# A software-pipelined transformer stream on one core: its loop written out, and another order of each engine's work in a step

## What was changed

The two nested loops of the stream become plain Python loops, so that all 48 bodies of the six layers are written out and every wait is on a constant; the drain bodies stay as they were. Work for which the looped form needed a runtime condition now asks for `l > 0`. Beside that, the order of stages inside a step changes, on all four engines:

| engine | order in a step before | order after |
|---|---|---|
| TensorE | scores, q/k transposes, value product, value projection, q/k projection, p transposes, output product | scores, value product, q/k transposes, p transposes, q/k projection, output product, value projection |
| ScalarE | qkT, oT, rn, v copy, exp, square, xs_hi | rn, oT, qkT, xs_hi, exp, v copy, square |
| VectorE | residual, mask and max, own, crossed, sum of squares, 1/sum, p copy | residual, 1/sum, mask and max, sum of squares, p copy, own, crossed |
| GpSimd | xs_lo (stage 3), p scaling, rot scaling (stage 7), clamp, rot sum | rot scaling (stage 8), rot sum, p scaling, clamp, xs_lo (stage 2) |

The feed-forward's products on TensorE now stand next to the projections, except the variance (ahead of the scores, step 3 instead of 2) and gate 2 (between the two groups of transposes); gate 0 moves from step 6 to 4. The reciprocal on VectorE moves from stage 11 to 12. The centring product of step 0 stands last in its step.

```diff
--- before.py
+++ after.py
@@ -935,15 +935,9 @@
             def body(l, q):
                 for k in range(BODY):
                     emit(l, q, k)
-            body(0, 0)
-            body(0, 1)
-            with eng.Fori(0, LAYERS - 1) as l:
-                with eng.Fori(2, QUADS) as q:
+            for l in range(LAYERS):
+                for q in range(QUADS):
                     body(l, q)
-                body(l + 1, 0)
-                body(l + 1, 1)
-            with eng.Fori(2, QUADS) as q:
-                body(LAYERS - 1, q)
             body(LAYERS - 1, QUADS)
             body(LAYERS - 1, QUADS + 1)
 
...
             def renew(self):
-                return self.layer_start(0) and not self.fixed
+                return self.layer_start(0) and self.l > 0
 
...
-                def v_gone():
-
-                    if not at.fixed or at.U + k - 10 < LAYERS * UNITS:
-                        pe.wait_ge(L["v"], at.P + (k - 8) // 2)
-                    elif k == 0:
-                        pe.wait_ge(L["z"], QUADS + at.F)
-                    else:
-                        gone, each, done = SHARED_AHEAD_OF_FFN[k]
-                        pe.wait_ge(Fm[gone], each * at.F + done)
-
...
-                if at.ffn(14):
-                    v_gone()
-                    pe.wait_ge(Fm["w2_in"], 32 * (at.lf + 1))
-                    pe.wait_ge(Fm["u"], 3 * at.F + 3)
-                    for c, (c0, m) in enumerate(FF_CHUNKS):
-                        last = nc.tensor.matmul(ffn_ps[:, :], w2[0:m, c, :], uf[0:m, c, :], start=(c == 0), stop=(c == 2))
-                    last.then_inc(Fm["y_mm"], 1)
+                if on(15):
+                    pe.wait_ge(L["pT"], n(15) + 1)
+                    pe.wait_ge(L["v"], at.pair(15) + 1)
+                    if at.again(15, 1):
+                        pe.wait_ge(L["oT"], n(15))
+                    if on(16) and (k - 16) % 4 == 3:
+                        pe.wait_ge(L["res"], at.batch(16) + 1)
+                    for h in range(G):
+                        rows = slice(h % 2 * DL, h % 2 * DL + DL)
+                        last = nc.tensor.matmul(oT_ps[rows, h // 2 * T:(h // 2 + 1) * T], v_sb[:, (k - 15) % 8, h, :], pTl[:, (k - 15) % 2, h, :], start=True, stop=True)
+                    last.then_inc(L["PV"], 1)
...
-                if at.ffn(6):
-                    v_gone()
-                    pe.wait_ge(Fm["w1_split"], at.lf + 1)
-                    pe.wait_ge(Fm["xn"], at.F + 1)
-                    gate(0)
-                if at.ffn(10):
-                    v_gone()
-                    value(0)
-                if on(15):
-                    pe.wait_ge(L["pT"], n(15) + 1)
-                    pe.wait_ge(L["v"], at.pair(15) + 1)
-                    if at.again(15, 1):
-                        pe.wait_ge(L["oT"], n(15))
-                    if on(16) and (k - 16) % UB == UB - 1:
-                        pe.wait_ge(L["res"], at.batch(16) + 1)
+                if at.ffn(8):
+                    if at.values_at(7):
+                        pe.wait_ge(L["v"], at.P + 0)
+                    else:
+                        pe.wait_ge(Fm["gate"], 3 * at.F + 2)
+                    gate(2)
+                if on(13):
+                    pe.wait_ge(L["pn"], n(13) + 1)
+                    if at.again(13, 1):
+                        pe.wait_ge(L["pT"], n(13))
                     for h in range(G):
-                        rows = slice(h % 2 * DL, h % 2 * DL + DL)
-                        last = nc.tensor.matmul(oT_ps[rows, h // 2 * T:(h // 2 + 1) * T], v_sb[:, (k - 15) % 8, h, :], pTl[:, (k - 15) % 2, h, :], start=True, stop=True)
-                    last.then_inc(L["PV"], 1)
-                if on(9) and k % 2 == 1:
-                    if at.ffn(15):
-                        pe.wait_ge(L["z"], QUADS + at.F + 1)
-                    elif at.ffn(1, 3, 7, 9, 11, 13):
-                        gone, each, done = SHARED_AHEAD_OF_V[k]
-                        pe.wait_ge(Fm[gone], each * at.F + done)
-                    elif at.again(9, 2):
-                        pe.wait_ge(L["v"], at.pair(9))
-                    if at.renew() and k in (9, 11):
-                        pe.wait_ge(L["wqkv_split"], l * WEIGHT_GROUPS + UB + (k - 9) // 2 + 1)
-                    g = (k - 9) % UB
-                    split_product(v_ps[:, :], [x[:, (k - 9) // UB % 4, :] for x in xs], [w[:, 2, g * G * DL:(g + 2) * G * DL] for w in wqkv]).then_inc(L["proj"], 1)
-                if at.ffn(12):
-                    v_gone()
-                    value(2)
+                        last = nc.tensor.transpose(pT_ps[:, h * T:(h + 1) * T], p[:, (k - 13) % 4, h, :], ident[:, :])
+                    last.then_inc(L["T2"], 1)
                 if on(4):
                     if k % UB == 0:
                         pe.wait_ge(L["xs"], at.batch(4) + 1)
@@ -1141,30 +1121,22 @@
                     g = k % UB
                     split_product(banks[k % 2][:, :].rearrange("p (a n) -> p a n", a=2), [x[:, (k - 4) // UB % 4, :] for x in xs],
                                   [w[:, 0:2, g * G * DL:(g + 1) * G * DL] for w in wqkv]).then_inc(L["proj_qk"], 1)
-                if at.ffn(6):
-                    pe.wait_ge(Fm["gate"], 3 * at.F + 1)
-                    gate(1)
-                if at.ffn(8):
-                    v_gone()
-                    gate(2)
-                if on(13):
-                    pe.wait_ge(L["pn"], n(13) + 1)
-                    if at.again(13, 1):
-                        pe.wait_ge(L["pT"], n(13))
-                    for h in range(G):
-                        last = nc.tensor.transpose(pT_ps[:, h * T:(h + 1) * T], p[:, (k - 13) % 4, h, :], ident[:, :])
-                    last.then_inc(L["T2"], 1)
-                if at.ffn(0):
-                    v_gone()
-                    pe.wait_ge(L["res"], at.F * QUAD + QUAD)
-                    nc.tensor.matmul(ffn_ps.rearrange("p (a n) -> p a n", a=QUAD), centre_w[:, :], shifted(at.ffn_batch(), QUAD), start=True, stop=True).then_inc(Fm["centre"], 1)
-                if at.ffn(2):
-                    v_gone()
-                    pe.wait_ge(Fm["xsq"], at.F + 1)
-                    nc.tensor.matmul(ffn_ps[:, :], mean_w[:, :], xsq[:, :], start=True, stop=True).then_inc(Fm["var"], 1)
                 if at.ffn(10):
-                    pe.wait_ge(Fm["u"], 3 * at.F + 1)
-                    value(1)
...
+                if at.ffn(6):
+                    if at.values_at(5):
+                        pe.wait_ge(L["v"], at.P - 1)
+                    else:
+                        pe.wait_ge(Fm["gate"], 3 * at.F + 1)
+                    gate(1)
+                if at.ffn(10):
+                    pe.wait_ge(Fm["u"], 3 * at.F + 1)
+                    value(1)
+                if on(9) and k % 2 == 1:
+                    if at.ffn(1):
+                        pe.wait_ge(Fm["xcg"], at.F + 1)
+                    elif at.ffn(3):
+                        pe.wait_ge(Fm["rstd"], at.F + 1)
+                    elif at.ffn(5):
+                        pe.wait_ge(Fm["gate"], 3 * at.F + 1)
+                    elif at.ffn(7):
+                        pe.wait_ge(Fm["gate"], 3 * at.F + 2)
+                    elif at.ffn(9):
+                        pe.wait_ge(Fm["gate"], 3 * at.F + 3)
+                    elif at.ffn(11):
+                        pe.wait_ge(Fm["u"], 3 * at.F + 2)
+                    elif at.ffn(13):
+                        pe.wait_ge(Fm["u"], 3 * at.F + 3)
+                    elif at.ffn(15):
+                        pe.wait_ge(L["z"], QUADS + at.F + 1)
+                    elif at.again(9, 2):
+                        pe.wait_ge(L["v"], at.pair(9))
+                    if at.renew() and k in (9, 11):
+                        pe.wait_ge(L["wqkv_split"], l * WEIGHT_GROUPS + UB + (k - 9) // 2 + 1)
+                    g = (k - 9) % UB
+                    split_product(v_ps[:, :], [x[:, (k - 9) // UB % 4, :] for x in xs], [w[:, 2, g * G * DL:(g + 2) * G * DL] for w in wqkv]).then_inc(L["proj"], 1)
+                if at.ffn(0):
+                    if at.values_at(-1):
+                        pe.wait_ge(L["v"], at.P - 4)
+                    else:
+                        pe.wait_ge(L["z"], QUADS + at.F)
+                    pe.wait_ge(L["res"], at.F * QUAD + QUAD)
+                    nc.tensor.matmul(ffn_ps.rearrange("p (a n) -> p a n", a=QUAD), centre_w[:, :], shifted(at.ffn_batch(), QUAD), start=True, stop=True).then_inc(Fm["centre"], 1)
+                if at.ffn(4):
+                    if at.values_at(3):
+                        pe.wait_ge(L["v"], at.P - 2)
+                    else:
+                        pe.wait_ge(Fm["rstd"], at.F + 1)
+                    pe.wait_ge(Fm["w1_split"], at.lf + 1)
+                    pe.wait_ge(Fm["xn"], at.F + 1)
+                    gate(0)
+                if at.ffn(12):
+                    if at.values_at(11):
+                        pe.wait_ge(L["v"], at.P + 2)
```

(174 more changed lines are left out.)

33 lines of the change are left out of this document (6 added, 27 removed).

## What the kernel has to compute

```python
def reference(x, ctx_2048, mask, ...):
    # part 1: one relative-position attention layer (8 heads), then one cross-attention layer, each with its residual
    # the stream: 6 layers of local attention (16 heads of 64, window 32) and a gated feed-forward, on x of (32, 128, 128)
    def attn_layer(x, Wqkv, qs, ksc, Wo):
        q, k, v = jnp.split(x @ Wqkv, 3, -1)              # heads: (b, 16, 128, 64)
        q, k = l2norm(q) * qs, l2norm(k) * ksc
        q = q * cos * scale + rotate_half(q) * sin * scale
        k = k * cos / scale + rotate_half(k) * sin / scale
        return local_attention(q, k, v) @ Wo               # banded softmax(8 q k^T) v
    def ffn_layer(x, g, bln, W1, b1, W2, b2):
        xn = layernorm(x) * g + bln
        a, gate = jnp.split(xn @ W1 + b1, 2, -1)           # 2 x 341 columns
        return a * gelu(gate) @ W2 + b2
    ...
    for l in range(6):
        x = attn_layer(shift_tokens(x), ...) + x
        x = ffn_layer(x, ...) + x
    return x
```

## Baseline

| | |
|---|---|
| time, median of 3 | 4423.99 us (4423.98 to 4425.69) |
| the profiled execution | 4425.53 us, span 4423.4 us |
| TensorE (PE) busy | 4139.7 us, 94% |
| VectorE (DVE) / ScalarE (ACT) / GpSimd (POOL) busy | 3504.4 us, 79% / 3332.6 us, 75% / 3073.5 us, 69% |
| part 1, 0 to 850 us | PE 705.5 us busy |
| 850 to 1000 us, first bodies without a loop | PE 148.8 us busy of 150 |
| 2200 to 2800 us | PE 580.1, DVE 498.4, ACT 493.9, POOL 473.1 us busy of 600; granted clock 0.99 |
| chain that ended last | PE 81%, ACT 6%, issue 5%, DVE 4%, POOL 3% |
| the four transposes of p in TensorE's timeline at 2048.50 and 2054.29 us | 0.53 us to the scores behind them, 0.43 us to the output product behind them |
| a group of eight score matmuls (timeline, 2070.76 us and most others) | 0.71 to 0.72 us |

### Profiler output for the unedited kernel

One profiled execution on the slowest core, in us unless ns is written; L12 is line 12 of the kernel. 1 busy time (PEld: TensorE's weight loads), 2 busy tenths in 40 slices (PEclk: granted clock), 3 DMA queues, 4 the chain that ended last, 5 costly groups with the idle time before them and its releaser, 6 DMA issues.

```text
span 4423.4 us, 109929 instructions
## 1 busy us (share of the span) xinstructions
PE 4139.7 (94%) x30384; PEld 3146.8 (71%) x30384; DVE 3504.4 (79%) x11903; ACT 3332.6 (75%) x11558; POOL 3073.5 (69%) x3387
## 2 busy tenths in 40 slices
PE   7888887999999999999999999999999999999997
PEld 5777775777767677767777677777677776777774
DVE  5666674888878888878888787888788887888884
ACT  1554553888878788878888787888788887888885
POOL 2333332987878787878787787878787877887773
PEclk9999997999999999999999999999999999999997
DMA  4222221000000000000000000000000000000000
GB/s 142 78 87 82 77 86 55 5 1 1 0 1 7 22 1 1 1 6 22 1 1 1 1 6 22 0 1 0 6 22 1 1 1 1 8 2 1 1 1 20
DMA packets 76145, 85.06 MB, mean 19 GB/s; under 512 B 13622, under 2 KB 69396, under 8 KB 74836
## 3 DMA queue, kind: packets, MB, share of 16 engines
q1 hardware_dynamic: 75732, 80.87, 5.7%
HBM read 45.33 MB, written 35.52 MB: 18 GB/s over the span
## 4 chain that ended last, share of the span: by engine, by line
PE 81%; ACT 6%; issue 5%; DVE 4%; POOL 3%; DMA 0%; DVEq 0%; SPq 0%; POOLq 0%; ACTq 0%; PEldq 0%
PE bank L453 11%; PE bank_pair L1084 10%; PE bank L1117 9%; PE bank L1098 9%; PE bank L1174 8%; PE bank L1155 7%; PE bank L455 7%; PE bank L454 7%; PE bank L1091 3%; ACT p L1231 1%; PE bank_pair L557 1%; PE bank L551 1%; PE bank L533 1%; PE bank L1164 1%; ACT p L634 1%
## 5 line engine op out<-in xcount | busy, mean ns | idle before, releaser
L1231 ACT ACTIVATE p<-p,mx 128x128 f32<-128x128 f32 x3072 | 1189.5, 392 | 93.2 <-DVE mx L1310 92.5
L1417 POOL TENSOR_TENSOR rot<-own_crossed 128x512 f32<-128x512 f32 x768 | 982.5, 1279 | 0.2 <-issue 0.2
L1391 POOL TENSOR_TENSOR rot<-rot,rn 128x512 f32<-128x512 f32 x768 | 804.5, 1048 | 134.2 <-ACT rn L1218 133.3
L1310 DVE CUSTOM_DVE_ANT_0 p<-bank_pair,band_f 128x128 f32<-128x128 f32 x3072 | 707.2, 285 | 143.6 <-PE bank L1155 81.0
L1386 POOL TENSOR_TENSOR p<-p,ri 128x512 f32<-128x512 f32 x768 | 801.4, 1044 | 20.7 <-issue 13.3
L1201 ACT ACTIVATE qkT<-bank 128x512 f32<-128x512 f32 x768 | 453.0, 590 | 395.5 <-PE bank L1098 391.4
L1084 PE MATMUL bank_pair<-qkT 64*128 64x128 f32 x6144 | 554.9, 299 | 40.5 <-DVE mx L1310 21.5
L1231 ACT ACTIVATION_READ_ACCUMULATOR p<-p,mx 128x1 f32 x3072 | 589.0, 192 | 0.0
L1329 DVE TENSOR_TENSOR own_crossed<-bank,rot_tab 128x512 f32<-128x512 f32 x768 | 527.3, 687 | 67.4 <-ACT sq L1260 62.8
L1361 DVE COPY pTl<-bank 128x512 f32<-128x512 f32 x768 | 513.4, 668 | 83.9 <-PE bank L1155 79.5
L453 PE MATMUL bank<-wqkv_hi,xs_lo 128*128 128x512 f32 x1152 | 534.5, 464 | 44.8 <-ACT xcg L1237 22.6
(11 more groups left out here) (198 smaller groups left out, 7405.2 us busy)
## 6 DMA issues: line engine op xcount, KB each, us to landing
pos_scratch<-pos_sb SPq DMA_DIRECT2D x32, 1020.0 KB, 4.4
sc<-pos_scratch SPq DMA_DIRECT2D x32, 512.0 KB, 4.0
wqkv_raw<-in_L_ffn_Wqkv SPq DMA_DIRECT2D x6, 1536.0 KB, 7.6
ctx_sb<-in_ctx SPq DMA_DIRECT2D x32, 128.0 KB, 3.5
wo<-in_L_ffn_Wo SPq DMA_DIRECT2D x6, 512.0 KB, 4.2
mrow<-in_mask_BxS_fk SPq DMA_DIRECT2D x1, 2048.0 KB, 7.7
x_all<-in_x SPq DMA_DIRECT2D x4, 512.0 KB, 8.8
out<-res SPq DMA_DIRECT2D x8, 256.0 KB, 2.3
```

Of the source, the lines that this page charges most:

```text
L1231: last = nc.scalar.activation(p[:, j, h, :], p[:, j, h, :], ACT.Exp, bias=mx[:, j, h:h + 1], scale=-1.0, accum_out=psums[:, j, h:h + 1])
L1310: last = nc.vector.tensor_tensor_reduce(p[:, (k - 10) % 4, h, :], s_ps[:, h % 2, h // 2 * T:(h // 2 + 1) * T], band_f[:, :], -1.0, -3 * MA ...
L1391: nc.gpsimd.tensor_tensor(rot[:, j4, :, :], rot[:, j4, :, :], rn[:, jr, (k - 7) % 2, :].unsqueeze(2).to_broadcast([128, 2 * G, DL]), ALU.m ...
L1417: nc.gpsimd.tensor_tensor(rot[:, j4, :, :], own[:, j4, :, :], crossed[:, j4, :, :], ALU.add).then_inc(L["rot0"], 1)
```

## Timing with the edit

Change in run time: -3.3%.

The changed kernel takes 4280.1 us (median of 4, 4277.26 to 4280.78) against 4424.4 us: ratio 0.9672, 95% interval 0.9655 to 0.9689. That is 144 us less, where 170 us less were forecast (4250 us, range 4165 to 4325).

The account below looks back on a forecast made before the run. TensorE, busy 97% of the stream, was taken as the bound. Gaps 82, clock behind them 30, xcg wait 20 and fewer shape changes 38 sum to 170 us less: 4250 us, range 4165 to 4325.

Parts of the forecast that it names:

- All long gaps are code that arrives late behind a jump: TensorE's long gaps on p, issue and xs_lo are one thing, late instructions at loop entries, exits and jumps: 82 us.
- the stretch from 850 to 1000 us: Start of the stream, read as loop-free first bodies that show no such long gap on TensorE.
- The wait for xcg goes by the new order: TensorE's value product of step 1, placed behind transposes and projection, stops waiting for xcg: 20 us in all.
- Constants alone give nothing: Constant waits in themselves gain nothing: TensorE's transpose group has 0.66 us with constants and in the loop.
- Fewer changes of shape on TensorE, 0.05 us a unit, 38 us, and a few new waits: TensorE's shape changes fall from five to four a unit, saving 38 us; a few new waits expected, nothing deducted.
- The clock behind a gap: Behind some 17 gaps TensorE runs at its lower clock, costing 1.5 to 2 us each: another 30 us.

## Looking back

### Why the forecast time held, and why its reasons mostly did not

**The main cause.** The change gains 144 us (4424.4 to 4280.1 us) by two things. Writing out the loops removes the jumps: with the old order and all bodies written out the kernel took 4346.7 us, 77 us less. The new order then gains the other 67 us, and nearly all of that at the start of a layer: the first body of a layer falls from 86.8 to 75.4 us, 5 x 11.4 = 57 us, while the other 43 bodies fall from 71.9 to 71.65 us, some 11 us. (A body is 16 steps of the stream; the stream has 48.) The gains overlap, since the new order in the looped kernel alone took 4331.0 us, 93 us less: it hides most of the short jump's cost too.

**"All long gaps are code that arrives late behind a jump" (82 us, and 30 us of clock): wrong as one thing.** It was also too large: the 82 us were scaled up from a stretch of 1600 us with three of the four far jumps and three of the five layer starts, while over the whole stream those three waits of TensorE (for GpSimd's p, for GpSimd's xs_lo and "issue", where it waits for nothing that the profile shows) add up to 27.6 + 16.5 + 17.3 = 61.4 us. The kernel before had three kinds of gap.
- At the four jumps back to the head of the loop over layers TensorE is without an instruction for 3.8 to 5.6 us, while the other engines finish what they have and then stand too (around 2062 us the last of them stops 2.5 us before TensorE goes on), and TensorE works on at a granted clock of 0.50. Such a body costs 5.3 to 7.3 us more than 71.9. With only this loop put back into the changed kernel the time was 4306.1 us, 26 us more, all in four bodies. The wait "issue" was this and nothing else. The Trainium skill, "Runtime: NRT & Kernel Launch", section "Instruction fetch mechanics", says that a taken branch to a place outside the two instruction pages held makes the sequencer fetch it by DMA before it goes on, and names unrolling as the way out. The traces agree that the stall stands at the far jump and goes with it; that it is the fetch itself, no run here shows. At each of these jumps the next layer's weights were being loaded as well. The same load without a jump left TensorE busy for 4.87 of 5 us in the changed kernel, so it is no stall by itself; whether it makes the jump dearer was not tried.
- At a jump back of the inner loop only VectorE is late. In the kernel before it idles 2.94 us at the head of a body, ahead of the row maxima mx, and ScalarE, GpSimd and TensorE wait for it; with the loops undone and the old order kept it goes on there without a pause:

```profile
1081.88 0.29 DVE L1310 CUSTOM_DVE_ANT_0 p<-bank_pair,band_f 128x128 f32<-128x128 f32 x1 [2.94 <-PE bank L1155]
```
```profile
1082.96 0.71 PE L1084 MATMUL bank_pair<-qkT 64*128 64x128 f32 x8 [0.75 <-DVE mx L1310]
...
1085.60 0.50 PE L453 MATMUL bank<-wqkv_hi,xs_lo 128*128 128x512 f32 x1 [0.76 <-ACT xcg L1237]
```

  The first line is VectorE, the others TensorE behind it: 1.4 us a turn in 25 turns, 2.6 us in four of the last layer and 5.2 us in its last body, 51 us. With the 25 us of the far jumps that is 76 us, and undoing the loops gained 77.
- The gaps on p (the probabilities that GpSimd scales) and xs_lo (the low part of the stream's input) are no jumps. They stood nearly unchanged, 42 us in all after 44, when the loops were written out and the order kept. At the start of a layer ScalarE rounds a group of the next weights last in its step, and GpSimd, which works in program order, wanted it first in the same step; so the scaling of p, the rotation and xs_lo stood behind that wait:

```profile
1311.94 1.27 POOL L1373 TENSOR_TENSOR wqkv_lo<-wqkv_raw,wqkv_hi 128x512 fp32r<-128x512 f32 x1 [2.59 <-ACT wqkv_hi L1195]
1313.17 1.04 POOL L1386 TENSOR_TENSOR p<-p,ri 128x512 f32<-128x512 f32 x1
```
```profile
1314.26 0.66 PE L1155 MATMUL bank<-ident,p 128*128 128x128 f32 x4 [3.97 <-POOL p L1386]
```

  The new order takes it a step later and last. This move alone, with the loops written out, brought 4346.7 to 4316.5 us, 30 of the 57 us, the first bodies then at 80.4 to 81.0 us. In all five VectorE's table product rot_x took 7.67 us; in the changed kernel it has 1.52 us. With the same move made in the looped kernel, three first bodies in which rot_x had 1.53 us took 73.1 us, and the two with 7.67 us took 80.5 and 81.0: so the slow rot_x costs 7.4 to 7.9 us a body, and without it the move brings 13.8 us a body, more than the 11.4 us of the whole new order. What the other moves add at a layer's start is, as far as these traces go, that rot_x begins at another moment and is not slowed; which of them does this was not tried.

The forecast was misled by a claim that was false: the stretch from 850 to 1000 us, which it took for loop-free and free of gaps, was the first two turns of the inner loop. It could not tell the kinds of gaps apart. That its sum came out near is in good part luck: for the gaps and the clock behind them and the wait for xcg it had 132 us, and the jumps (77 us) and the layer starts (57 us) gave 134, each for a reason of its own; too high a sum for the long gaps stood in for the short jumps, which it had not seen. The rest of the order gave 11 us where 38 were forecast, and that is about the difference between the 170 and the 144 us.

**"The wait for xcg goes by the new order" (20 us): right size, wrong reason.** xcg is the centred input of the feed-forward; once ScalarE has copied it out, the value projection may use the bank that the two share. This wait (22.6 us) and the one for mx (21.5 us) were the late VectorE at the inner jump; with the old order and no loop neither appears between 850 and 4200 us. And the new order brought the like of it back, as the wait for rstd (37.1 us).

**"Constants alone give nothing": right,** although its evidence, transposes of 0.66 us "with constants" and in the loop, compared the loop with the loop. Bodies with register waits had 71.6 to 71.7 us in the kernel with one loop, those with constants 71.65 us.

**"Fewer changes of shape on TensorE, 0.05 us a unit, 38 us, and a few new waits": both mis-sized.** The step became 0.20 us shorter, four times the guess: the group behind the q/k transposes starts after 0.50 us and not 0.59, the one behind the p transposes after 0.35 and not 0.53, and the group behind the last projection product after 0.32 and not 0.23. Over 16 steps that is 3.2 us a body, of which the feed-forward's new places seem to take some back: without its waits a body is 71.65 - 2.3 = 69.35 us of work, 2.6 us less than 71.9. But TensorE runs ahead of ScalarE and GpSimd then, and three waits appear that the old order hardly had when written out (1.4 us in all): the output product for oT (ScalarE's copy of the value product), the value projection for rstd (ScalarE's part of the layer norm), the first gate product for xn_lo (GpSimd's), 42.8 + 37.1 + 28.4 = 108 us, or 2.3 us a body. What is left of the order in an ordinary body is 0.25 us. With one of ScalarE's gelus moved back to the step it had before the kernel took 4261.5 us, 18.6 us less, its wait for oT falling from 42.8 to 20.6 us: part of what was lost was the place of one instruction, not a lack of engine time.

**The clock behind a gap (30 us, for 17 gaps): right in kind and near in size.** A scores group takes 1.23 us instead of 0.71 behind each of the far jumps of the kernel before, where the granted clock was 0.50, that is 1.2 and not 2.4 GHz. The four jumps put back into the changed kernel cost 26.7 us in their bodies, of which 17.2 were idle time, so 9.5 us are left. The first bodies of a layer, with the old order written out, have 14.9 us over the others, of which 9.6 are waits, so 5.3 us a body and 26 us in all are left. Together that is an estimate of 36 us, with all else in it that a gap costs.

### What to carry to other kernels

Before a loop is undone, ask of each gap which engine is late and at which place of the program it stands; a gap that repeats at the same place in written-out code is an order, not a jump. An engine that helps a rare task (here the next layer's weights) should not wait for it at the head of its step but take it last and one step late: here that took 30 us off. And a shorter cycle on the bounding engine is worth only what the others' places in the step let through: of 2.6 us a body, 0.25 were kept.

### What was not expected of the hardware

A product of VectorE with both inputs in SBUF (rot_x, 128 x 512, once in each of five layers) took 1.52 or 1.53 us in 33 cases and 7.66 or 7.67 us in seven, with nothing between, over the traces of all eight kernels. The seven were all five layers of the kernel with the loops undone and only GpSimd's part of the weights moved, and two of five of the looped kernel with that move. GpSimd worked without a gap in the fast cases as in the slow ones, and in all 40 rot_x ended 0.54 to 0.56 us behind the end of a GpSimd operation. The two kinds differ in what GpSimd had begun 0.10 to 0.18 us before rot_x began. In the fast cases it was a product of 128 x 512, 1.04 to 1.14 us long; rot_x got through behind it, and GpSimd's next operation was the one that took longer, 1.49 us and not 1.05, or 0.70 and not 0.27. In the slow cases it was the clamp ssc of 128 x 16, 0.33 to 0.39 us long; the next operation of GpSimd and five more followed without a gap, all at their usual length, and rot_x ended only when they paused. Why the clamp makes this difference is open: no run varied it.

The Trainium skill, "SBUF — State Buffer", section "Who interferes with whom", says that a VectorE instruction with two SBUF inputs contends with a GpSimd instruction that reads SBUF, and that the order of issue decides which of the two blocks. The traces agree that the two held each other up (7.67 us of one, 1.49 of the other), and show more: the wait did not end with one GpSimd instruction but lasted over six of them in a row.
